# A cross-attention and expert block on one core: the same steps in another order of the table that all engines walk

## The edit

`PARTS` lists its letters in another order, which has no effect: each letter keeps its list of steps. `EARLY_ORDER` and `L1_ORDER` hold the same letters, each as often, in another order. No instruction is added or taken away, no buffer or semaphore changes. The fixed start is as before.

```diff
         EARLY_ORDER = (
-            "sfqcPsQQbfrbPJVIfRVrcRgIfRJQfRnSQfrrRfKKRfKPnRKbfIRPKSJfA"
-            "KKbRfKKRxyIfKRsxRSJfA"
-            "sRKfgKPKRyfKPIRyKRSnJfA"
...
+            "ssqQQcbfPbJrPIfIgVfRVcRQfnRQfrJRfnSrRrfKRKfRKfKKPRSfJPIA"
+            "ybKfbKKKRfIyKRJxRfRSfsRyxA"
+            "sKRKPgKIfKRPJKRSfA"
...
         L1_ORDER = (
-            "iH"
-            "jkBH"
-            "jH"
-            "hH"
-            "H"
...
+            "BH"
+            "H"
+            "H"
+            "jH"
+            "ikH"
```

More of the change, by code:

```diff
@@ L362, in build @@
             "s": [("split", c, h) for c in range(0, NC) for h in range(2)],
+            "q": [("wq", 1)],
+            "Q": [("parts", gi) for gi in range(NG)],
+            "c": [("kc", t) for t in range(KC)],
+            "b": [("stats", c, h) for c in range(1, NC) for h in range(2)],
             "f": [("prep", n) for n in range(len(PREP))],
[L364 to L365 removed]
             "P": [("proj", p, k) for p in range(GR // 2) for k in range(KC)],
[L367 to L368 removed]
+            "J": [("low", g) for g in range(GR)],
             "r": [("kr", gi) for gi in range(NG)],
[L370 removed]
+            "I": [("hi", g) for g in range(GR)],
+            "g": [("rsqrt", c) for c in range(1, NC)],
             "V": [("val", n) for n in range(2)],
[L372 removed]
             "R": [("rows", g, q) for g in range(GR) for q in range(TJ)],
[L374 removed]
             "n": [("norm", c, h) for c in range(1, NC) for h in range(2)],
@@ L378, in build @@
             "A": [("av", g) for g in range(GR)],
+            "y": [("second", n) for n in range(6)],
             "x": [("xt", c, h) for c in range(1, NC) for h in range(2)],
-            "y": [("second", n) for n in range(6)],
             "u": [("uz", n) for n in range(TJ * NC)],
@@ L390, in build @@
             "C": [("score", n) for n in range(TJ * NC)],
+            "W": [("weights", n) for n in range(TJ * NC)],
             "E": [("exp", n) for n in range(TJ * NC)],
-            "W": [("weights", n) for n in range(TJ * NC)],
             "T": [("wtr", n) for n in range(TJ * NC)],
@@ L439, in build @@
[L439 to L461, removed]
@@ new lines, in build @@
+            "ChCDTEDWWDThGDEH"
+            "WTBhphUH"
+            "UUTH"
+            "H"
+            "H"
+            "UijhljoDDlBH"
+            "NUDDFNUhhUH"
+            "H"
+            "ChUEGCH"
+            "EZDWZGDH"
+            "ZZhWTH"
+            "BGEhhCUUDCUWhUWBhDhH"
+            "ELH"
+            "H"
+            "pDlhhUUUTDH"
+            "TUH"
+            "TDDGH"
+            "lNH"
+            "DDhDoBjFUH"
+            "NH"
+            "DCEECjH"
+            "hUhZZCUCUH"
@@ L487, in build @@
+            "UhhUGUZUZH"
+            "DGZXhZXBUhH"
+            "hUGDXUUDBDH"
+            "H"
+            "hhGH"
+            "BhDhUaDH"
+            "UXDhDH"
+            "UUahaaH"
+            "eDeDeeDD"
         )
```

72 lines of the change are left out of this document (32 added, 40 removed).

## The program it belongs to

```
# layer 0: cross-attention with 16 heads of width 16
xq  = ada_ln(x, cond);  xkv = ada_ln(ctx, cond)
q = xq @ Wq + bq;  k, v = split(xkv @ Wkv + bkv)
x = x + softmax(q k^T / sqrt(16)) v @ Wp + bp
# layer 1: single-head attention over the context as "evidence", then 3 experts and a gate
nx = layer_norm(x);  w = softmax(nx Wq (ctx Wk)^T / 16);  ev = w @ (ctx Wv)
combined = [nx, ev, cond]
h_e  = silu(combined @ e_w1[e] + e_b1[e])            # 3 x 512 hidden units
routed = sum_e softmax(combined @ router_W + b)[e] * (h_e @ e_w2[e] + e_b2[e])
g = sigmoid(silu(combined @ gate_w1 + b) @ gate_w2 + b)
x = x + g * (routed @ out_w + out_b)
```

## Baseline

| | us |
|---|---|
| median of 3 runs | 436.37 (435.59 to 436.40) |
| the profiled execution | 436.02 |
| its span, from the first to the last instruction | 434.0 |
| PE busy in the span | 413.0 (95%) |
| DVE, ACT, POOL busy | 326.9, 211.4, 205.5 |

### Its profile

One profiled execution on the slowest core, in us unless ns is written; L12 is line 12 of the kernel. 1 busy time (PEld: TensorE's weight loads), 2 busy tenths in 40 slices (PEclk: granted clock), 3 DMA queues, 4 the chain that ended last, 5 costly groups with the idle time before them and its releaser, 6 DMA issues.

```text
span 434.0 us, 6956 instructions
## 1 busy us (share of the span) xinstructions
PE 413.0 (95%) x2319; PEld 322.8 (74%) x2319; DVE 326.9 (75%) x814; ACT 211.4 (49%) x372; POOL 205.5 (47%) x322
## 2 busy tenths in 40 slices
PE   7988888889999999999999999999999999999995
PEld 5766554566656666755789889898888898989985
DVE  7688868887897888689958788779568575565662
ACT  3756837655674563663423735563423655521220
POOL 4277868877753234101257332453454234265255
PEclk9999989999999999999999999999999999999999
DMA  8922411313200200001100000001000100001001
GB/s 274 400 60 87 145 36 40 95 36 87 60 15 12 74 12 14 1 2 42 39 1 2 0 2 1 2 0 50 1 2 1 50 0 2 2 0 50 0 2 48
DMA packets 8179, 18.93 MB, mean 44 GB/s; under 512 B 1009, under 2 KB 2545, under 8 KB 8017
## 3 DMA queue, kind: packets, MB, share of 16 engines
q1 hardware_dynamic: 7200, 15.55, 10.9%
q0 software_dynamic: 656, 2.29, 2.0%
q10 hardware_dynamic: 288, 0.66, 0.4%
HBM read 13.97 MB, written 2.10 MB: 37 GB/s over the span
## 4 chain that ended last, share of the span: by engine, by line
PE 76%; DVE 12%; issue 4%; POOL 4%; DMA 2%; ACT 1%; POOLq 0%; SPq 0%; DVEq 0%
PE bank L1364 47%; PE pair L1364 16%; PE pair L1502 3%; DVE nm L1102 3%; POOL xq L670 3%; PE bank L1536 2%; DVE xq L1119 2%; PE bank L1533 2%; DMA wss_sb<-in_wss 2%; PE bank L1384 1%; DVE kc L1063 1%; PE bank L1548 1%; DVE xh L1012 1%; DVE lnt L994 1%; PE bank L1655 1%
## 5 line engine op out<-in xcount | busy, mean ns | idle before, releaser
L723 POOL TENSOR_TENSOR hs<-hid,hs 128x512 fp32r<-128x512 f32 x48 | 64.1, 1342 | 85.3 <-DVE hs L1281 85.2
L926 ACT ACTIVATE hid<-bank,ab 128x512 f32<-128x512 f32 x56 | 38.4, 688 | 81.2 <-PE bank L1364 60.3
L1364 PE MATMUL bank<-nx,w1h 128*128 128x512 f32 x224 | 71.6, 401 | 0.0
L1364 PE MATMUL pair<-w2h,hs 128*128 128x256 f32 x384 | 70.5, 283 | 0.0
L1102 DVE TENSOR_REDUCE nm<-pair 128x4 f32<-128x616 f32 x64 | 51.0, 796 | 18.3 <-PE pair L1502 17.3
L1364 PEld LDWEIGHTS pair<-w2h,hs 128*128 128x128 f32 x384 | 60.6, 189 | 1.8
L1364 PE MATMUL pair<-w2l,hs 128*128 128x256 f32 x192 | 54.2, 282 | 0.0
L857 ACT ACTIVATE pt<-bank 128x512 f32<-128x512 f32 x72 | 40.7, 597 | 25.2 <-PE bank L1364 24.4
L1364 PEld LDWEIGHTS bank<-nx,w1h 128*128 128x128 f32 x224 | 39.4, 189 | 6.6 <-ACT hid L926 0.3
L1364 PE MATMUL bank<-wh,m_ev 128*128 128x512 f32 x112 | 44.1, 394 | 0.0
L1364 PE MATMUL bank<-nx,w1l 128*128 128x512 f32 x112 | 44.1, 394 | 0.0
(11 more groups left out here) (215 smaller groups left out, 888.3 us busy)
## 6 DMA issues: line engine op xcount, KB each, us to landing
xq<-xq SPq DMA_DIRECT2D x15, 128.0 KB, 2.3
stage<-in_w1n POOLq DMA_DIRECT2D x7, 256.0 KB, 3.1
w1e_sb<-in_w1e SPq DMA_DIRECT2D x1, 1792.0 KB, 6.9
x_sb<-in_x SPq DMA_DIRECT2D x3, 512.0 KB, 8.8
stage<-in_w1a SPq DMA_DIRECT2D x3, 512.0 KB, 11.1
stage<-in_ew2T SPq DMA_DIRECT2D x3, 512.0 KB, 4.0
out_x<-x_sb SPq DMA_DIRECT2D x3, 512.0 KB, 2.7
wss_sb<-in_wss SPq DMA_DIRECT2D x2, 512.0 KB, 6.8
```

What stands on the lines that cost most here:

```text
L723: g_.tensor_tensor(hs[:, q % 3, 1, :], hid[:, (M1 * c + HORD.index(m)) % 2, :], hs[:, q % 3, 0, :], ALU.subtract).then_inc(hl_r, 1)
L926: A(hid[:, n % 2, :], B_H[n % 2][:, :], ACT.Silu, bias=ab1[:, m, c // CPB:c // CPB + 1]).then_inc(h_r, 1)
L1364: ins = mm(dst, a, b_, start=first and i == 0, stop=last and i == len(terms) - 1, skip_group_check=free)
```

## Timing with the edit

Change in run time: -1.1%.

| | before | changed |
|---|---|---|
| median, us | 436.22 (435.59 to 436.40, 4 runs) | 431.01 (430.48 to 433.05, 4 runs) |
| profiled execution, us | 436.02 | 430.99 |
| its span, us | 434.0 | 429.2 |
| ratio of the medians | | 0.9892 (0.9858 to 0.9925) |

The changed kernel is 1.1% faster, 5.2 us, where 1.8 us were forecast (434.2, with a range down to 431.6). The direction was right. The size was not.

A forecast was written before the change was run, and what follows sets the result against it. PE was taken as full from 207.5 us and nearly full from 113.5, with gains only before, in waits on POOL and DVE. Terms -1.5 - 0.8 + 0.5 = -1.8 took 436.02 to 434.2 us; range 431.6 to 437.9.

The forecast's parts named there:

- Start: Kernel start: key product first, so DVE's first key parts start 1.1 to 1.2 us earlier; -1.1 us at that place.
- Keys(0, 0) and group 2's casts: Layer 0, groups 0 to 2: `keys(0, 0)` some 0.4 us later, group 2's casts at about 56.8 as before; term 0.
- Group 2: Around PE's 1.65 us wait before `keys(2, 0)`: `av(1)` fills it, group 3's casts at 66.2 instead of 67.67; -1.5 us.
- groups 3 and 4: Between the casts of groups 3 and 4: less DVE and POOL work, 8.9 us instead of 9.8; -0.8 us.
- 77.4 to 113.5: Layer 0 from 77.4 us: work ahead of each casting evens out by group 9; term 0, bounds -1.5 and +1.5.
- 113.5 to 207.5: Rest of layer 0: PE nearly full, groups 14 and 15 in the same order; term 0, bounds -0.7 and +0.7.
- Layer 1: From the first `hidden`: only loss possible, second gate half some 0.4 us late for `hidden(0, 3)`; +0.5 us, bounds 0 and +1.5.
- The signs to watch: Refuting signs: casts 3 and 4 unmoved, lower clock elsewhere before 200 us, layer 1 above 223 us; first `hidden` expected near 205.5.
- Rival 1: Before 113.5 us: the waits removed at 59 and 67 us come back; 435.7 us, up to 437; chance 0.22.
- Rival 2: Layer 1: DVE falls 7 us behind, PE waits 1.6 us at two places; alone 437.4 us; chance 0.18.
- Rival 3: Layer 0: no 1.2 GHz stretch and the start's 1.1 us kept; 431.4 to 432.8 us; chance 0.17.
- The rule on the shared interface: Group 2's casts beside DVE's splitting of x: POOL and VectorE contend, so they stay at 2.19 us; at 1.77, sum 433.8.

The follow-up runs named there:

- c_cut0: Changed order up to `av(0)`, the order of the kernel before behind it; ratio to before 1.0018 (0.9999 to 1.0037).
- n_group2: Kernel before with three steps moved: `rows(3, 0)` ahead of `av(1)`, `low(3)` ahead of `rows(2, 2)`, `low(4)` ahead of `keys(2, 4)`; ratio 1.0055.
- e_wait4: Kernel before, old order; POOL delays four clearings of xq until DVE's SBUF copy or normalising is done; ratio 0.9938 (0.9921 to 0.9956).
- h_cut4_wait: Changed order up to `av(4)`, old order behind; POOL waits at four xq clearings and holds `second(5)` for DVE's `split(2,0)`; ratio to before 0.9917, median 432.34 us.
- c_cut4: Changed order up to `av(4)`, everything else in the order of the kernel before; ratio to before 0.9960 (0.9946 to 0.9974).
- b_l1_after: Layer-0 order of the kernel before with the layer-1 order of the changed kernel; ratio to before 1.0015 (1.0004 to 1.0027).

## Review

### Why the prediction was right in direction and wrong in size

- **Start (-1.1, used up by group 2).** Right. First key part at 18.48, turning of group 1 -1.17 (forecast -0.6), nothing left at group 3 by c_cut0.
- **Keys(0, 0) and group 2's casts.** Turning of group 0 +0.20 (forecast +0.4); casts of group 2 at 56.41 instead of 56.8.
- **Group 2 (-1.5) and groups 3 and 4 (-0.8).** The direction and the places were right, the sum partly by luck: -2.39 at the casts of group 4 for -2.3. The split was -1.27 and -1.12. The reason was incomplete: n_group2 shows that these moves are worth nothing by themselves. And by e_wait4's -0.51 about 0.5 of it is the lower clock, which I had counted at nothing; the moves bring some 1.9 where I had 2.3.
- **77.4 to 113.5 and 113.5 to 207.5 (0 and 0).** This step failed. From the casts of group 4 to the first `hidden` the gain grows from 2.39 to 5.25 us (207.53 to 202.28 in the timelines), where I had 0, with bounds of -1.5 and -0.7. The lists of work were right, and so was that they come out even. Wrong was to weigh each instruction with one duration: four copies of DVE took 3.0 us longer in the order before, because POOL cleared xq beside them, and the casts of group 10 took 2.28 us where they now take 1.77. The rows of the trace showed it (1.46 and 1.85 us for two L994 where the earlier trace rows have 0.73), and L1012 at 1.28 us. I had looked for waits, and this is none. e_wait4 shows 3.0 us on the old order, 2.6 of them by the copies and 0.4 by the casts of group 10. That the new order avoids the meetings is a by-product of where its steps stand, and nothing in the prediction foresaw it. Up to about 1 us of the gain may still be the later order's own (h_cut4_wait).
- **Layer 1 (+0.5).** Right: +0.39.
- **The signs to watch.** None of the three signs of being wrong came true (the casts that stay, a lower clock elsewhere before 200 us, more than 223 us in layer 1), since none watches the groups 5 to 15. The one place named behind them was off: the first `hidden` at 202.28 for 205.5.
- **The rivals.** Rival 1 (the gain goes back before 113.5) was wrong for this change. c_cut4 seemed to be a case of it, but what took its 1.6 us was a stretched L1014. Rival 2 was refuted by b_l1_after. Rival 3's time (431.4 to 432.8) came close to the one measured, by luck: of its reason only the clock is right, for 0.5 us.
- **The rule on the shared interface.** It was cited for the casts of group 2, as a price of 0.4 us that stays, with 1.77 us for the other casts. That was too narrow: the casts of group 10 had 2.28 us before, those of group 2 took 2.48 us now, and what DVE itself pays beside POOL was the larger by far. The Trainium skill (GPSIMD Engine Reference, section 1, Specifications) says that POOL's interfaces are shared with VectorE and contended by DVE instructions with two SBUF inputs or in a two-port mode. The traces agree in part. The reductions and L1119, which read PSUM, keep their duration beside POOL (L1102 at 89.90 in the changed kernel takes 0.79 us beside a clearing), and L1014, with its two SBUF inputs, was stretched beside L639. But beside a clearing L1014 kept its 0.69 us ten times, while the copies, with one SBUF input, were stretched; whether they run in a two-port mode no run shows.

The sum with what was measured: -1.9 (moves up to group 4), -0.5 (clock), -3.0 (stretches and the casts of group 10, as in e_wait4), +0.4 (layer 1) gives -5.0; the last matmul stands at -4.87. The sum closes on one trace of each kernel, and executions of one order differ by 0.5 us.

### What to carry to other kernels

Before two orders are compared by sums of work, look whether one instruction form has several durations in the trace. The excess over its shortest can be a cost of what runs beside it, and then it moves with the order. Here a wait on the idle engine (POOL), which lets the busy engine (DVE) finish its copy first, made the kernel 2.7 us faster. It is cheap to try where one engine has idle time and the other is waited for. And a move that pays within a new order need not pay by itself: n_group2 took the visible part of a good change and lost 2.4 us.

### What the runs showed of the hardware

- The two DVE copies waited inside their own duration for POOL's clearing of xq, if it began between 0.6 us ahead of their start and 0.16 us behind it: L1012 took up to 1.28 us instead of 0.42 beside a clearing of 0.95 us, ending 0.29 us after it, and a single L994 up to 1.26 instead of 0.41, ending 0.15 us after it. The profile shows no wait, only a longer instruction. A clearing that began 0.22 to 0.38 us into an L994 did not stretch it; three that began 0.22 to 0.24 us into it took 1.06 or 1.08 us themselves instead of 0.95. These distances are between recorded starts, and a profile's spans on POOL are rough. Beside other POOL instructions the same copies paid less (0.74 us for an L1012 beside L635 at 52.79, 0.55 beside casts at 57.46). In the other direction the price was smaller (four casts in 2.19, 2.28 and 2.48 us instead of 1.77).
- L1014 (two SBUF inputs, 0.69 us) took 2.28 us when POOL's L639 began 0.65 us after it, and 0.69 when L639 began 0.05 us behind its end. A few hundredths of a us decided over 1.6 us. Beside a clearing it took 0.69 us each of ten times.
- In layer 1 DVE has instructions with several durations by the dozen (L1310, with its operands in SBUF, 672 ns in the mean before and 573 in the changed kernel, while L1316, which reads `pair`, stays at 476 and 477). They cost nothing that the traces show, since PE was busy for all of it. What runs beside each of them was not followed up.

```profile
L1316 DVE SCALAR_TENSOR_TENSOR acc<-pair,pr,acc 128x256 f32<-128x256 f32 x44 | 20.0, 477 | 6.5 <-PE pair L1364 6.4
L1310 DVE SCALAR_TENSOR_TENSOR acc<-b,pr,acc 128x256 f32<-128x256 f32 x32 | 16.4, 573 | 0.1
```

- The granted clock fell to its lower level, 1.2 GHz, at different places in executions of one order: at 60.1 us behind a wait of 1.65 us, at 72 behind three shorter ones, or not at all.
